# A two-layer block kernel whose last stage takes its bias in 512-column matmuls, works by half chunks and stands inside the attention block

## The chip, the cores and the metric

The kernel runs as one program on one core of a Trainium2 chip. The metric is the device time of that program in microseconds, the median of several runs; lower is better. The core has a matrix engine (TensorE, PE in the rows), three engines for elementwise work (VectorE or DVE, ScalarE or ACT, GpSimd or POOL), one that issues transfers (SyncE or SP), an on-chip memory of 128 partitions, and PSUM: eight banks of 512 words per partition, into which TensorE writes and which VectorE and ScalarE read.

## The reference

The input is x of 4 x 1024 x 256. Four blocks follow one another, each of the form x = x + layernorm(block(layernorm(x))): attention with 16 heads of 16 and an output product, a mixture of experts, attention with keys and values that all heads share, and a spectral filter. Only the last two matter here:

```python
def _layernorm(x, axis=-1, eps=1e-05):
    m = jnp.mean(x, axis=axis, keepdims=True)
    v = jnp.var(x, axis=axis, keepdims=True)
    return (x - m) / jnp.sqrt(v + eps)

def _L1_ffn_ref(x, w_freq_real, w_freq_imag, bias):
    w = jax.lax.complex(w_freq_real, w_freq_imag)
    x_freq = jnp.fft.fft(x, axis=-1)
    y_freq = jnp.einsum('bnd,do->bno', x_freq, w)
    y = jnp.real(jnp.fft.ifft(y_freq, axis=-1))
    return y + bias

x = x + _layernorm(_L1_attn_ref(_layernorm(x, axis=-1), ...), axis=-1)
x = x + _layernorm(_L1_ffn_ref(_layernorm(x, axis=-1), ...), axis=-1)
```

The filter is linear over the last axis, so the kernel folds both transforms and the weights into one real 256 x 256 matrix (`m.fold`), and the spectral block is one product with it plus the bias.

## The kernel before

The 4096 tokens are 32 tiles of 128, in 8 chunks of 4 tiles. x stays on the chip (`m.x`). Attention runs in 32 halves (16 groups of four heads, two halves of 512 queries each). `attention` writes one program per engine by hand; the engines meet only at semaphores, and each executes its instructions in the order written. In a half, TensorE computes scores S (for the maxima) and transposed scores, ScalarE takes the exponentials, TensorE multiplies them with V (`pv`), ScalarE copies the result (`take_out`), TensorE transposes it back (`out_item`), and VectorE divides by the sums into `m.z` (`out`).

The spectral stage (`spectral`) follows attention of layer 1. Per chunk c it needs: layernorm of z (the attention's output), addition to x, layernorm of that (`xln`), then:

- `turn(c)` on TensorE: 8 transposes of `xln` into two PSUM banks (0 and 1, or 2 and 3);
- `copy_xt(c)` on ScalarE: those two banks into `xt`;
- `product(c)` on TensorE: for each of 4 tiles a bias matmul (a row of ones against the bias, split in a high and a low row, 33 rows, type fp32r) that starts a 256-column half bank, and two fp32 matmuls with `m.fold`; two banks (4 and 5, or 6 and 7);
- `y_part(c)` on VectorE: mean and variance of the 4 tiles, from PSUM;
- `take_rstd` on GpSimd: four operations of 128x4, minus mean, variance + eps, power -1/2, and their product (the shift);
- `y_norm(c)` on ScalarE: four activations with that scale and shift, PSUM to `yn`;
- `add(c)` on VectorE: x + yn, over the whole chunk; then SyncE stores the chunk.

TensorE's order is turn 0, and then for each c: turn c+1, product c. ScalarE's is copy 0, copy 1, and then y_norm c, copy c+2. VectorE's is y_part c, add c-1. Product c waits for copy c and for y_norm c-2, whose banks it takes over.

The layernorms ahead of the product are made in three ways. Chunks 0 to 5 (`front`) are made by GpSimd during attention, from half 8 on, in three steps each over three halves. Chunk 6 is made by VectorE with two calls on GpSimd ("early", in attention's last half). Chunk 7, whose attention ends last, is made in the stage itself by VectorE: z statistics, z normalisation, addition, x statistics, x normalisation. GpSimd also prepares the two bias rows once ("bias", at the start of layer 1's attention).

The stage is a block of its own: attention's block ends with a barrier of all engines, and `last["run"]()` opens the next.

Of the kernel before, what the change touches and what calls it, by code (L numbers as in the profile page):

```python
# [32 lines left out]
P = 128  # L33
# [595 lines left out]
def attention(nc, m, layer, stacks, nxt, max_dram, loads=None, io=None):  # L629
# [12 lines left out]
    with ExitStack() as ctx:  # L642
# [116 lines left out]
        def _(sp):  # L759
# [33 lines left out]
            loop(sp, period)  # L793

        @block.gpsimd
        def _(pool):
# [42 lines left out]
            nxt["gpsimd"](pool, "early")  # L839

        @block.tensor
        def _(pe):
# [101 lines left out]
            loop(pe, period)  # L944

        @block.scalar
        def _(act):
# [41 lines left out]
            loop(act, period, per=TURNS)  # L989

        @block.vector
        def _(dve):
# [37 lines left out]
            loop(dve, period, chain, 1)  # L1030

# [474 lines left out]
def spectral(nc, m, ctx, io, out):  # L1506
# [9 lines left out]
    def sem(name):  # L1516
        return ctx.enter_context(nc.semaphore(f"spec_{name}"))

    z_stats, z_rstd, x_stats, x_rstd, y_stats, y_rstd = (
        sem("z_stats"), sem("z_rstd"), sem("x_stats"), sem("x_rstd"), sem("y_stats"), sem("y_rstd"))  # L1520
# [5 lines left out]
    W = CHUNK * D  # L1526

# [18 lines left out]
    yn = [tiles(m.scratch[:, i * W:(i + 1) * W]) for i in range(2)]  # L1546
    xt = [m.scratch[:, (2 + i) * W:(3 + i) * W].rearrange("p (c t) -> p c t", c=KC) for i in range(2)]
# [4 lines left out]
    bn = [sb(f"bn{i}", [P, 2, CHUNK, 6]) for i in range(3)]  # L1552
    mv = [sb(f"mv{i}", [P, 2, CHUNK, 2]) for i in range(3)]
    var = [sb(f"var{i}", [P, CHUNK]) for i in range(3)]
    minus_mean = sb("minus_mean", [P, CHUNK])
    rstd = [sb(f"rstd{i}", [P, 2, CHUNK]) for i in range(3)]
    shift = sb("shift", [P, 2, CHUNK])
    front_mean, front_rstd = sb("front_mean", [P, CHUNK]), sb("front_rstd", [P, CHUNK])
    bias = sb("bias", [LOW_ROW + 1, D])
    bias_parts = sb("bias_parts", [LOW_ROW + 1, D], F32R)  # L1560
# [9 lines left out]
    def gpsimd(pool, part="rest", c=None, stage=None):  # L1570
# [45 lines left out]
        def take_rstd(k, par, stats, ready, count):  # L1616

            pool.wait_ge(stats, count)
            ge(pool, ready, count - 1)
            if k == 2:  # L1620
                pool.tensor_tensor(minus_mean[:, :], mv[k][:, par, :, 0], m.minus_one[:, :], ALU.mult)  # L1621
            then(pool.tensor_tensor(var[k][:, :], mv[k][:, par, :, 1], m.eps[:, :], ALU.add))  # L1622
            last = pool.tensor_tensor(rstd[k][:, par, :], var[k][:, :], m.minus_half[:, :], ALU.pow)  # L1623
            if k == 2:
                then(last)
                ge(pool, y_normal, count - 2)
                last = pool.tensor_tensor(shift[:, par, :], minus_mean[:, :], rstd[k][:, par, :], ALU.mult)  # L1627
            last.then_inc(ready, 1)

        def y_part(c):  # L1630
            take_rstd(2, c % 2, y_stats, y_rstd, c + 1)

        if part == "bias":
            pool.memset(ones[:, :].bitcast(F32), 1.0)
            pool.memset(bias[:, :], 0.0).then_inc(bias_cleared, 1)
            pool.wait_ge(bias_loaded, 32)
            none = m.zeros[0:LOW_ROW + 1, :].rearrange("p (o n) -> p o n", o=1).to_broadcast(
                [LOW_ROW + 1, D // BLOCK, BLOCK])
            then(pool.tensor_tensor(bias_parts[:, :].rearrange("p (o n) -> p o n", n=BLOCK),
                                    bias[:, :].rearrange("p (o n) -> p o n", n=BLOCK), none, ALU.add))  # L1640
            low = slice(LOW_ROW, LOW_ROW + 1)
            then(pool.tensor_tensor(bias_parts[low, :], bias[low, :], bias_parts[low, :].bitcast(F32), ALU.subtract))
        elif part == "front":
            front(c, stage)
        elif part == "early":
            take_rstd(0, 0, z_stats, z_rstd, 1)
            take_rstd(1, 0, x_stats, x_rstd, 1)
        else:
            take_rstd(0, 1, z_stats, z_rstd, 2)
            y_part(0)  # L1650
            take_rstd(1, 1, x_stats, x_rstd, 2)
            for c in range(1, CHUNKS):
                y_part(c)

    def tensor(pe):
# [23 lines left out]
        turn(0)  # L1679
        for c in range(CHUNKS):  # L1680
            if c + 1 < CHUNKS:
                turn(c + 1)
            product(c)

    def scalar(act):
        def copy_xt(c):
            act.wait_ge(xt_full, c + 1)
            ge(act, y_full, c - 1)
            act.copy(xt[c % 2], m.psum[:, XT_BANK + 2 * (c % 2):XT_BANK + 2 * (c % 2) + 2, :]).then_inc(xt_ready, 1)  # L1689

        def y_norm(c):
            act.wait_ge(y_rstd, c + 1)
            ge(act, res_ready, c - 1)
            bank = Y_BANK + 2 * (c % 2)
            for t in range(CHUNK):
                ins = act.activation(yn[c % 2][:, t, :], m.psum[:, bank + t // 2, (t % 2) * D:(t % 2 + 1) * D],  # L1696
                                     ACT.Identity, scale=rstd[2][:, c % 2, t:t + 1], bias=shift[:, c % 2, t:t + 1])
# [3 lines left out]
        copy_xt(1)  # L1701
        for c in range(CHUNKS):
            y_norm(c)
            if c + 2 < CHUNKS:
                copy_xt(c + 2)

    def vector(dve, part="rest"):
        def statistics(k, par, src, done):
            for t in range(CHUNK):
                ins = dve.bn_stats(bn[k][:, par, t, :], src(t))  # L1710
            dve_chain.then(ins)
            for t in range(CHUNK):
                ins = dve.bn_aggr(mv[k][:, par, t, :], bn[k][:, par, t, :])  # L1713
            ins.then_inc(done, 1)

        def normalise(k, par, out, src):
            for t in range(CHUNK):
                ins = dve.tensor_scalar(out(t), src(t), mv[k][:, par, t, 0:1], rstd[k][:, par, t:t + 1],
# [3 lines left out]
        def z_part(c):  # L1722
            statistics(0, c % 2, lambda t: z_chunk(c)[:, :, t, :], z_stats)

        def x_part(c):
            dve.wait_ge(z_rstd, c - FRONTS + 1)
            dve_chain.then(normalise(0, c % 2, lambda t: zn[:, t, :].rearrange("p (g n) -> p g n", g=G),
                                     lambda t: z_chunk(c)[:, :, t, :]))
            dve_chain.then(dve.tensor_tensor(x_chunk(c), x_chunk(c), zn, ALU.add))
            statistics(1, c % 2, lambda t: x_chunk(c)[:, t, :], x_stats)  # L1730

        def x_norm(c):
            dve.wait_ge(x_rstd, c - FRONTS + 1)
            normalise(1, c % 2, lambda t: xln[c][:, t, :], lambda t: x_chunk(c)[:, t, :]).then_inc(xln_ready, 1)

        def y_part(c):
            dve.wait_ge(y_full, c + 1)
            bank = Y_BANK + 2 * (c % 2)
            statistics(2, c % 2, lambda t: m.psum[:, bank + t // 2, (t % 2) * D:(t % 2 + 1) * D], y_stats)

        def add(c):
            dve.wait_ge(y_normal, c + 1)
            dve.tensor_tensor(x_chunk(c), x_chunk(c), yn[c % 2], ALU.add).then_inc(res_ready, 1)  # L1743

        if part == "early":
            z_part(CHUNKS - 2)
            x_part(CHUNKS - 2)
            x_norm(CHUNKS - 2)
            return
        z_part(CHUNKS - 1)  # L1750
        y_part(0)
        x_part(CHUNKS - 1)
        for c in range(1, CHUNKS):
            y_part(c)
            if c == 1:
                x_norm(CHUNKS - 1)
            add(c - 1)
        add(CHUNKS - 1)

    def sync(sp, part="rest"):  # L1760
# [5 lines left out]
        out_view = out.rearrange("(c t p) d -> c p t d", p=P, t=CHUNK)  # L1766
        for c in range(CHUNKS):
            sp.wait_ge(res_ready, c + 1)
            sp.dma_start(out_view[c], x_chunk(c)).then_inc(stored, 16)
        sp.wait_ge(stored, 16 * CHUNKS)  # L1770

    def run():
        with nc.Block() as block:  # L1773
            @block.gpsimd
            def _(pool):
                gpsimd(pool)

            @block.tensor
            def _(pe):
                tensor(pe)  # L1780

            @block.scalar
            def _(act):
                scalar(act)

            @block.vector
            def _(dve):
                vector(dve)

            @block.sync  # L1790
            def _(sp):
                sync(sp)

    return {"gpsimd": gpsimd, "vector": vector, "sync": sync, "run": run}


def build(nc, io, out):
# [5 lines left out]
    with ExitStack() as ctx:  # L1803
# [59 lines left out]
```

## Time and profile before

| | us |
|---|---|
| median of 3 runs | 1984.11 (1983.59 to 1984.18) |
| the profiled execution | 1983.18 |
| its span, first to last instruction | 1981.4 |
| TensorE busy | 1902.1 (96%) |
| VectorE busy | 1611.0 (81%) |
| ScalarE busy | 1281.4 (65%) |
| GpSimd busy | 408.0 (21%) |

The rows of a trace count from the span's start. A busy time of TensorE is modelled (matmuls are pipelined), so the pace of matmuls is read from their starts, not from their durations. The chain of waits goes back from the last instruction: at each step to what released it, or to the instruction before it on its engine; "issue" in it is time for which the profile shows no cause.

### The profile page before, as it was taken

The numbers are of one execution on the slowest core, as the hardware profiler recorded it, in microseconds if no ns is written. First come the engines' busy times: TensorE is split into PE (matmuls) and PEld (weight loads), VectorE is DVE, ScalarE is ACT, GpSimd is POOL, SyncE is SP. The second block draws the span as 40 slices with busy tenths as digits, with TensorE's granted clock in tenths as the row PEclk, the third lists the DMA queues.
The fourth block names the chain that finished last, engine by engine and source line by source line (L and its number), as shares of the span: only waits on it lengthen the run. The fifth ranks groups of instructions, "written<-read, shape, count | busy, mean of one in ns | idle before, by whom it ended". The sixth has DMA issues, their size and how long they took to land. (4 is left out here: it accounts for less than half of the span.)

```text
span 1981.4 us, 37152 instructions
## 1 busy us (share of the span) xinstructions
PE 1902.1 (96%) x10704; PEld 890.8 (45%) x10704; DVE 1611.0 (81%) x2367; ACT 1281.4 (65%) x2473; POOL 408.0 (21%) x781
## 2 busy tenths in 40 slices
PE   7899999999999999899999989999999999999997
PEld 6733333333333333377777643333333333333344
DVE  7599999999999998167887748999999999999834
ACT  3337777777777777733333232777777777777763
POOL 2100000000000000134443300000454154245413
PEclk9969999999999999989999995999999999999999
DMA  6732112211111221000000152121122112112002
GB/s 230 239 93 43 35 35 38 54 34 34 42 34 35 38 54 29 1 1 1 0 0 0 47 152 50 37 41 34 34 48 43 35 37 39 34 34 48 12 2 85
DMA packets 82939, 93.28 MB, mean 47 GB/s; under 512 B 38960, under 2 KB 51898, under 8 KB 82874
## 3 DMA queue, kind: packets, MB, share of 16 engines
q1 hardware_dynamic: 81920, 91.70, 19.7%
q10 hardware_dynamic: 960, 0.85, 0.1%
q8 instruction: 30, 0.49, 0.1%
q14 instruction: 29, 0.24, 0.0%
HBM read 60.49 MB, written 32.01 MB: 47 GB/s over the span
## 5 line engine op out<-in xcount | busy, mean ns | idle before, releaser
L973 ACT ACTIVATE scratch<-psum 128x512 f32<-128x512 f32 x2048 | 1067.1, 603 | 367.8 <-PE psum L904 366.9
L1015 DVE TENSOR_REDUCE minus_max<-psum 128x1 f32<-128x1024 f32 x1024 | 1205.9, 1219 | 116.1 <-PE psum L852 115.9
L904 PE MATMUL psum<-q_stack,k_stack 50*128 50x512 f32 x2048 | 800.0, 465 | 3.2 <-DVE minus_max L1015 0.4
L852 PE MATMUL psum<-k_stack,q_stack 48*128 48x512 f32 x2048 | 695.6, 454 | 17.3 <-PEq L605 10.3
L852 PEld LDWEIGHTS psum<-k_stack,q_stack 48*128 48x128 f32 x2048 | 320.2, 191 | 527.7 <-DVE minus_max L1015 483.2
L878 PE MATMUL psum<-scratch,v_group 128*32 128x512 f32 x4096 | 547.9, 607 | 7.1 <-ACT scratch L958 2.0
L904 PEld LDWEIGHTS psum<-q_stack,k_stack 50*128 50x128 f32 x2048 | 334.7, 185 | 190.6 <-ACT scratch L973 158.1
L819 POOL TENSOR_TENSOR max_parts<-turned,zeros 128x32 fp32r<-128x32 f32 x64 | 16.3, 254 | 871.4 <-DVE turned L1021 871.4
L878 PEld LDWEIGHTS psum<-scratch,v_group 128*32 128x32 f32 x4096 | 82.5, 108 | 140.4 <-ACT scratch L973 75.2
L1428 DVE SCALAR_TENSOR_TENSOR scratch<-psum,v_res,scratch 128x256 f32<-128x256 f32 x256 | 107.6, 477 | 46.6 <-issue 22.3
L1194 PE MATMUL psum<-k_stack,x_pieces 128*128 128x512 f32 x256 | 106.1, 414 | 0.0
L1196 PE MATMUL psum<-k_stack,x_pieces 128*128 128x512 f32 x256 | 102.3, 400 | 0.0
L1195 PE MATMUL psum<-q_stack,x_pieces 128*128 128x512 f32 x256 | 101.5, 396 | 0.0
L458 DVE TENSOR_TENSOR scratch<-psum,scratch 128x1024 fp32r<-128x1024 f32 (+1 forms) x32 | 34.5, 1086 | 59.6 <-ACT scratch L473 59.3
L805 POOL COPY v_group<-v_res 128x512 f32<-128x512 f32 (+1 forms) x32 | 19.5, 613 | 291.9 <-PE psum L878 240.3
L473 ACT CAST scratch<-psum 128x1024 fp32r<-128x1024 f32 (+1 forms) x32 | 28.6, 904 | 71.4 <-PE psum L542 27.9
L1285 ACT ACTIVATE v_res<-x_res,v_res 128x256 f32 (+1 forms) x32 | 17.5, 594 | 87.1 <-POOL v_res L1147 87.1
L1001 DVE RECIPROCAL inverse<-psum 128x16 f32<-128x16 f32 x64 | 16.5, 258 | 56.1 <-PE psum L866 56.1
L1196 PEld LDWEIGHTS psum<-k_stack,x_pieces 128*128 128x128 f32 x256 | 49.0, 191 | 11.2
L866 PEld LDWEIGHTS psum<-ident,scratch 128*128 128x128 f32 x256 | 27.2, 142 | 59.2 <-ACT scratch L973 50.3
L1194 PEld LDWEIGHTS psum<-k_stack,x_pieces 128*128 128x128 f32 x256 | 49.3, 193 | 9.8 <-issue 0.5
L1195 PEld LDWEIGHTS psum<-q_stack,x_pieces 128*128 128x128 f32 x256 | 49.3, 192 | 9.3
(157 smaller groups left out, 1431.2 us busy)
## 6 DMA issues: line engine op xcount, KB each, us to landing
q_stack<-q_parts SPq DMA_DIRECT2D x384, 64.0 KB, 2.1
k_stack<-k_parts SPq DMA_DIRECT2D x192, 128.0 KB, 4.2
q_parts<-scratch SPq DMA_DIRECT2D x16, 1024.0 KB, 4.2
k_parts<-scratch SPq DMA_DIRECT2D x8, 1024.0 KB, 4.2
x_res<-in_x SPq DMA_DIRECT2D x8, 512.0 KB, 6.9
q_stack<-max_parts SPq DMA_DIRECT2D x256, 4.0 KB
out<-x_res SPq DMA_DIRECT2D x8, 512.0 KB, 2.9
expert_w_sb<-in_expert_w SPq DMA_DIRECT2D x2, 1024.0 KB
```

The source lines that it names most:

```text
L458: dve.tensor_tensor(parts[i][r, 1, 0:blocks[i], :], in_psum(i), parts[i][r, 0, 0:blocks[i], :].bitcast(F32), ALU.subtract).then_inc(low[i], 1)
L473: act.copy(parts[i][r, 0, 0:blocks[i], :], in_psum(i)).then_inc(high[i], 1)
L852: ins = pe.matmul(m.psum[:, S_BANK + 2 * slot + kh, :], m.q_stack[rows, half_r % 4, pair, t * P:(t + 1) * P], m.k_stack[rows, half_r // 2 ...
L866: ins = pe.transpose(m.psum[:, out_bank(r), t * P:(t + 1) * P], zt[(r - 1) % 2][:, t * P:(t + 1) * P], m.ident[:, :])
L878: ins = pe.matmul(m.psum[h * VW:(h + 1) * VW, PV_BANK, :], m.v_group[:, r // 2 % 2, s, h, :], probs[s % P_SLOTS][:, h, :], start=(s == 0), ...
L904: pe.matmul(m.psum[:, bank, :], m.k_stack[rows, r // 2 % 2, h // 2, s * P:(s + 1) * P], m.q_stack[rows, r % 4, h // 2, :], start=True, sto ...
L973: act.activation(probs[s % P_SLOTS][:, h, :], m.psum[:, st_ring(r, i)[0], :], ACT.Exp, scale=SCALE).then_inc(exp_done, 1)
L1015: dve.tensor_reduce(m.minus_max[:, par, unit:unit + 1], banks, AX.XY, ALU.max, negate=True).then_inc(item_done, 1)
L1194: pe.matmul(dst, x_high[par][:, k, t, :], w[0], start=(k == 0), stop=False)
L1195: pe.matmul(dst, x_high[par][:, k, t, :], w[1], start=False, stop=False)
L1196: ins = pe.matmul(dst, x_low[par][:, k, t, :], w[0], start=False, stop=(k == KC - 1))
L1428: dve.scalar_tensor_tensor(out=y[par][:, t, :], in0=m.psum[:, E_BANK + use_bank(s, t), half * D:(half + 1) * D], scalar=weights[:, par, t, ...
```

## The change

Layer 0 is not touched. Five things are changed in the spectral stage:

1. The bias. `bias_parts` holds the bias twice side by side (512 columns), and a product begins with two bias matmuls of 512 columns, one for each bank, in place of four of 256 among the others.
2. Halves. What follows the product (`y_full`, statistics, GpSimd's part, `y_norm`, `add`, the store) goes by half chunks of two tiles, one PSUM bank each; there are 16 units u, with a ring of 4 for the small buffers and `yn`.
3. GpSimd's part. VectorE now makes minus mean and variance + eps itself, with two `tensor_scalar` operations behind its aggregation (`parts`); GpSimd is left with the power and the multiplication (`scale_and_shift`).
4. Chunk 7. Its two normalisations go from VectorE to ScalarE (`z_norm` behind copy 1, `x_norm` behind copy 3).
5. The place. There is no second block: each engine's part is appended to its program in layer 1's attention block. TensorE's is cut in three: turn 0 ahead of attention's last output transposes, turn 1 and product 0 behind them, the rest after the last output has been taken. Attention's last output goes to bank 6 instead of 2, and `xt` has memory of its own instead of a part of `scratch`.

```diff
-            return {HALVES - 1: S_BANK, HALVES: S_BANK + 2}.get(r, ST_BANK + OUT_PLACE % ST_BANKS)
+            return {HALVES - 1: S_BANK, HALVES: ST_BANK + 2 if shared else S_BANK + 2}.get(r, ST_BANK + OUT_PLACE % ST_BANKS)
...
                     if s == 0 and 0 <= r - 1 < HALVES:
                         pv(J, r - 1, KT - 1)
+                    if shared and r == HALVES and s == 0:
+                        pe.wait_ge(out_done, HALVES - 1)
+                        nxt["tensor"](pe, "turn")
                     if s == OUT_STEP and r > 0:
                         out_item(J, r)
...
             loop(pe, period)
+            if shared:
+                pe.wait_ge(scaled, 1)
+                nxt["tensor"](pe, "first")
+                pe.wait_ge(out_done, HALVES)
+                nxt["tensor"](pe, "rest")
...
             loop(dve, period, chain, 1)
+            if shared:
+                dve.wait_ge(out_done, HALVES)
+                nxt["vector"](dve, "rest")
...
+        def scale_and_shift(spread, count, scale, var, shift, mean, scaled):
+
+            pool.wait_ge(spread, count)
+            then(pool.tensor_tensor(scale, var, m.minus_half[:, 0:var.shape[-1]], ALU.pow))
+            pool.tensor_tensor(shift, mean, scale, ALU.mult).then_inc(scaled, 1)
...
         def product(c):
-            ge(pe, y_normal, c - 1)
+            ge(pe, y_normal, 2 * (c + 1) - RING)
             pe.wait_ge(xt_ready, c + 1)
+            for i in range(2):
+                pe.matmul(m.psum[:, Y_BANK + (2 * c + i) % RING, :], ones[:, :], bias_parts[:, :],
+                          start=True, stop=False)
             for t in range(CHUNK):
-                dst = m.psum[:, Y_BANK + 2 * (c % 2) + t // 2, (t % 2) * D:(t % 2 + 1) * D]
-                pe.matmul(dst, ones[:, :], bias_parts[:, :], start=True, stop=False)
+                dst = m.psum[:, Y_BANK + (2 * c + t // HALF) % RING, t % HALF * D:(t % HALF + 1) * D]
                 for k in range(KC):
                     ins = pe.matmul(dst, xt[c % 2][:, k, t * P:(t + 1) * P], m.fold[:, k, :],
-                                    start=False, stop=(k == KC - 1))
-            ins.then_inc(y_full, 1)
+                                    start=False, stop=(k == KC - 1 and t % HALF == HALF - 1))
+                if t % HALF == HALF - 1:
+                    ins.then_inc(y_full, 1)
+        if part == "turn":
+            turn(0)
+        elif part == "first":
+            turn(1)
+            product(0)
+        else:
+            for c in range(1, CHUNKS):
+                if c + 1 < CHUNKS:
+                    turn(c + 1)
+                product(c)
...
         copy_xt(0)
         copy_xt(1)
+        z_norm()
         for c in range(CHUNKS):
-            y_norm(c)
+            y_norm(2 * c)
+            y_norm(2 * c + 1)
             if c + 2 < CHUNKS:
                 copy_xt(c + 2)
+            if c == 1:
+                x_norm()
...
+        def parts(var, mean, mv, done):
+
+            dve.tensor_scalar(mean, mv[:, :, 0], -1.0, 0.0, ALU.mult, ALU.add)
+            dve.tensor_scalar(var, mv[:, :, 1], EPS, 1.0, ALU.add, ALU.mult).then_inc(done, 1)
...
+        z_part(LAST)
         y_part(0)
+        y_part(1)
+        dve.wait_ge(z_normal, 1)
+        x_part(LAST)
+        add(0)
+        for u in range(2, UNITS):
+            y_part(u)
+            add(u - 1)
+        add(UNITS - 1)
...
-        for c in range(CHUNKS):
-            sp.wait_ge(res_ready, c + 1)
-            sp.dma_start(out_view[c], x_chunk(c)).then_inc(stored, 16)
+        for u in range(UNITS):
+            sp.wait_ge(res_ready, u + 1)
+            sp.dma_start(out_view[u], m.x[:, u * HALF:(u + 1) * HALF, :]).then_inc(stored, 16)
...
             attention(nc, m, 1, stacks[1], last, max_dram)
-            last["run"]()
```

On TensorE, from the last P·V matmuls of attention (`scratch`, `v_group`) to the first product; before:

```order
L878 MATMUL psum<-scratch,v_group 32x512 x3
L866 MATMUL psum<-ident,scratch 128x128 [waits zt_ready_1]
L866 MATMUL psum<-ident,scratch 128x128 x3
L642 UNCONDITIONAL_BRANCH
L1778 UNCONDITIONAL_BRANCH [waits barrier_Pool_Activation_PE_DVE_SP_release]
L1664 MATMUL psum<-ident,v_res 128x128 [waits spec_front_ready]
L1664 MATMUL psum<-ident,v_res 128x128 x7
L1664 MATMUL psum<-ident,v_res 128x128 [waits spec_front_ready]
L1664 MATMUL psum<-ident,v_res 128x128 x7
L1673 MATMUL psum<-spec_bias_parts,spec_ones 128x256 [waits spec_xt_ready]
L1675 MATMUL psum<-fold,scratch 128x256 x2
```

and now:

```order
L881 MATMUL psum<-scratch,v_group 32x512 x3
L1690 MATMUL psum<-ident,v_res 128x128 [waits spec_front_ready,out_done_1]
L1690 MATMUL psum<-ident,v_res 128x128 x7
L869 MATMUL psum<-ident,scratch 128x128 [waits zt_ready_1]
L869 MATMUL psum<-ident,scratch 128x128 x3
L1690 MATMUL psum<-ident,v_res 128x128 [waits spec_front_ready,scaled_1]
L1690 MATMUL psum<-ident,v_res 128x128 x7
L1698 MATMUL psum<-spec_bias_parts,spec_ones 128x512 [waits spec_xt_ready]
L1698 MATMUL psum<-spec_bias_parts,spec_ones 128x512
L1703 MATMUL psum<-fold,spec_xt 128x256 x8
```

Turn 0 (L1664, now L1690) has moved ahead of attention's output transposes (L866, now L869), the barrier is gone, and the four bias matmuls of a product have become two at its start.

On VectorE, one unit of the work behind the product; before, a chunk:

```order
L1710 BN_STATS spec_bn<-psum 128x6 [waits spec_y_full]
L1710 BN_STATS spec_bn<-psum 128x6 x3
L1713 BN_AGGR spec_mv<-spec_bn 128x2 [waits spec_dve_steps]
L1713 BN_AGGR spec_mv<-spec_bn 128x2 x3
L1743 TENSOR_TENSOR x_res<-x_res,scratch 128x1024 [waits spec_y_normal]
```

and now, a half chunk:

```order
L1763 BN_STATS spec_y_bn<-psum 128x6 [waits spec_y_full]
L1763 BN_STATS spec_y_bn<-psum 128x6
L1766 BN_AGGR spec_y_mv<-spec_y_bn 128x2 [waits spec_dve_steps]
L1766 BN_AGGR spec_y_mv<-spec_y_bn 128x2
L1771 TENSOR_SCALAR spec_y_mean<-spec_y_mv 128x2 [waits spec_dve_steps]
L1772 TENSOR_SCALAR spec_y_var<-spec_y_mv 128x2
L1799 TENSOR_TENSOR x_res<-x_res,scratch 128x512 [waits spec_y_normal]
```

The statistics go by two tiles, two small operations stand behind the aggregation, with a wait for it on the same engine, and the addition (L1743, now L1799) covers half as many words.

## Rows read from the trace of the kernel before

**Rows 1.** Stretches of the tail: length, busy time of each engine (count), PEclk, DMA

```profile
1915.00:1919.00 4.00, 2.60 (x20) 2.15 (x20) 2.47 (x10) 1.11 (x3) 0.17 (x1) 1.00 0.00 0
1919.10:1970.30 51.20, 49.41 (x208) 33.12 (x208) 24.87 (x80) 19.70 (x35) 19.03 (x31) 1.00 0.19 63
...
1975.00:1981.00 6.00, 0.00 (x0) 0.00 (x0) 1.23 (x1) 1.78 (x4) 0.00 (x0) 0.50 0.38 128
```

**Rows 2.** Waits from 1914 us on: total us, times, longest

```profile
ACT scratch L1696 <- POOL spec_shift L1627: 35.9, 8, 9.2
...
PEld psum L1673 <- issue: 11.2, 31, 1.2
```

**Rows 3.** Chain of waits, the stage's start: start us, us, what

```profile
1916.94 1.08 PE psum L1664 x8
...
1918.04 1.02 ACT scratch L1689
...
1919.10 0.38 PE psum L1673
...
1920.55 0.31 PE psum L1673
1920.86 1.06 PE psum L1675 x4
```

**Rows 4.** Timeline, attention's end: start us, us, engine and operation, [idle before]

```profile
1913.43 1.07 PE L878 MATMUL psum<-scratch,v_group 128*32 128x512 f32 x8 [0.95 <-ACT scratch L973]
1914.56 0.59 ACT L958 COPY scratch<-psum 128x512 f32<-128x512 f32 x1 [1.19 <-PE psum L878]
...
1915.20 0.66 PE L866 MATMUL psum<-ident,scratch 128*128 128x128 f32 x4 [0.71 <-ACT scratch L958]
1915.89 0.26 DVE L1001 RECIPROCAL inverse<-psum 128x16 f32<-128x16 f32 x1 [3.12 <-PE psum L866]
```

**Rows 5.** Chain of waits, a loop of two chunks, a turn, and the end

```profile
1937.71 1.44 DVE spec_bn L1710 x4
...
1939.16 0.39 DVE spec_mv L1713 x4
...
1939.62 1.09 POOL spec_minus_mean L1621
...
1942.03 0.21 POOL spec_shift L1627
...
1942.73 1.47 ACT scratch L1696 x3
...
1945.24 0.35 PE psum L1673
...
1950.78 0.87 PE psum L1664 x8
...
1969.19 1.07 PE psum L1675 x4
...
1976.81 1.23 DVE x_res L1743
```

**Rows 6.** Timeline of TensorE in layer 0's projection, fp32r matmuls of 256 and 512 columns

```profile
61.69 3.04 PE L542 MATMUL psum<-wv_parts,x_parts 128*128 128x256 f32 x24
64.56 2.92 PE L542 MATMUL psum<-x_parts,wq_parts 128*128 128x512 f32 x12
```

**Rows 7.** Groups by line and shape: busy us, mean ns, idle before

```profile
L1146 POOL TENSOR_TENSOR v_res<-v_res,minus_half 128x2 f32<-128x2 f32 x48 | 33.9, 707 | 3.8
```

**Rows 8.** Line 1673: duration ns min/median/max, first and last start

```profile
L1673 PEld LDWEIGHTS psum<-spec_bias_parts,spec_ones x32: 182/183/183, 1919.1 to 1968.8; 33*128 33x128 f32 x32
```

**Rows 9.** DMA issues: count, KB each, median us to landing

```profile
out<-x_res SPq DMA_DIRECT2D x8, 512.0 KB, 2.9
```

**Rows 10.** Timeline of GpSimd at the start of layer 1's attention

```profile
1201.11 0.72 POOL L1642 TENSOR_TENSOR spec_bias_parts<-spec_bias,spec_bias_parts 1x256 fp32r<-1x256 f32 x1
1210.23 0.26 POOL L819 TENSOR_TENSOR max_parts<-turned,zeros 128x32 fp32r<-128x32 f32 x1 [8.40 <-DVE turned L1021]
```

More of the change, by code:

```diff
@@ L839, in _ @@
             nxt["gpsimd"](pool, "early")
+            nxt["gpsimd"](pool)
         @block.tensor
@@ L1526, in spectral @@
     W = CHUNK * D
+    HALF = CHUNK // 2
+    UNITS, RING = 2 * CHUNKS, 4
+    LAST = CHUNKS - 1
     def tiles(words):
@@ L1638, in gpsimd @@
                 [LOW_ROW + 1, D // BLOCK, BLOCK])
-            then(pool.tensor_tensor(bias_parts[:, :].rearrange("p (o n) -> p o n", n=BLOCK),
-                                    bias[:, :].rearrange("p (o n) -> p o n", n=BLOCK), none, ALU.add))
             low = slice(LOW_ROW, LOW_ROW + 1)
-            then(pool.tensor_tensor(bias_parts[low, :], bias[low, :], bias_parts[low, :].bitcast(F32), ALU.subtract))
+            for t in range(HALF):
+                words = slice(t * D, (t + 1) * D)
+                then(pool.tensor_tensor(bias_parts[:, words].rearrange("p (o n) -> p o n", n=BLOCK),
+                                        bias[:, :].rearrange("p (o n) -> p o n", n=BLOCK), none, ALU.add))
+                then(pool.tensor_tensor(bias_parts[low, words], bias[low, :], bias_parts[low, words].bitcast(F32),
+                                        ALU.subtract))
         elif part == "front":
@@ L1645, in gpsimd, with tensor @@
         elif part == "early":
-            take_rstd(0, 0, z_stats, z_rstd, 1)
-            take_rstd(1, 0, x_stats, x_rstd, 1)
-        else:
[L1649 to L1655, printed above, removed]
+            z_scale(1)
+            x_scale(1)
+        else:
+            z_scale(2)
+            y_scale_of(0)
+            y_scale_of(1)
+            x_scale(2)
+            for u in range(2, UNITS):
+                y_scale_of(u)
+    def tensor(pe, part):
         def turn(c):
@@ L1722, in z_part @@
         def z_part(c):
-            statistics(0, c % 2, lambda t: z_chunk(c)[:, :, t, :], z_stats)
+            statistics(bn[0], mv[0], [z_chunk(c)[:, :, t, :] for t in range(CHUNK)])
+            parts(var[0][:, :], mean[0][:, :], mv[0], z_spread)
         def x_part(c):
-            dve.wait_ge(z_rstd, c - FRONTS + 1)
-            dve_chain.then(normalise(0, c % 2, lambda t: zn[:, t, :].rearrange("p (g n) -> p g n", g=G),
-                                     lambda t: z_chunk(c)[:, :, t, :]))
@@ L1729, in x_part @@
[L1729 to L1748, printed above, removed]
+            dve_chain.then(dve.tensor_tensor(x_chunk(c), x_chunk(c), zn, ALU.add))
+            statistics(bn[1], mv[1], [x_chunk(c)[:, t, :] for t in range(CHUNK)])
+            parts(var[1][:, :], mean[1][:, :], mv[1], x_spread)
@@ new lines, in y_part, with add @@
+        def y_part(u):
+            dve.wait_ge(y_full, u + 1)
+            ring = u % RING
+            statistics(y_bn[:, ring], y_mv[:, ring],
+                       [m.psum[:, Y_BANK + ring, t * D:(t + 1) * D] for t in range(HALF)])
+            parts(y_var[:, ring, :], y_mean[:, ring, :], y_mv[:, ring], y_spread)
+        def add(u):
+            dve.wait_ge(y_normal, u + 1)
+            x = m.x[:, u * HALF:(u + 1) * HALF, :]
+            dve.tensor_tensor(x, x, yn[u % RING], ALU.add).then_inc(res_ready, 1)
@@ L1749, in vector @@
+        if part == "early":
+            c = LAST - 1
+            z_part(c)
+            dve.wait_ge(z_scaled, 1)
+            dve_chain.then(normalise(0, lambda t: zn[:, t, :].rearrange("p (g n) -> p g n", g=G),
+                                     lambda t: z_chunk(c)[:, :, t, :]))
+            x_part(c)
+            dve.wait_ge(x_scaled, 1)
+            normalise(1, lambda t: xln[c][:, t, :], lambda t: x_chunk(c)[:, t, :]).then_inc(xln_ready, 1)
             return
-        z_part(CHUNKS - 1)
+        z_part(LAST)
```

134 lines of the change are left out of this document (60 added, 74 removed).

## The prediction

> **What bounds the kernel now.** I read four views: the stretches of the tail with the granted clock, the waits, the chain of waits, the timeline. Nothing that the change touches runs before the last exponentials of layer 1 except two GpSimd operations (below), so only the span from 1913 us to the end is at stake: 68 of 1981.4 us. In it the reader is to see three stages. (a) A head: the last P·V matmuls end at 1913.43 + 1.07 = 1914.50 [rows 4], but the first transposes of the spectral stage start at 1916.94 and the first bias matmul at 1919.10 [rows 3]. (b) The product phase, 1919.10 to 1970.28: 51.2 us in which TensorE is busy for 49.4 at a granted clock of 1.00, its 2.4 GHz level [rows 1]. The long wait of ScalarE for GpSimd's shift, 35.9 us in eight [rows 2], is idle time of an engine that TensorE feeds; but the chain leaves TensorE once every two chunks. In [rows 5] a product ends just before its statistics at 1937.71, and the next but one starts at 1945.24 only after statistics, GpSimd, normalisation and the next copy: a loop of 7.56 us, in which one product of 5.48 and two turns of 0.87 (7.22) fit, so TensorE idles about 0.35 us per two chunks and more at the start. (c) A drain: the last product ends at 1969.19 + 1.07 and its modelled tail, 1970.28, the last addition at 1976.81 + 1.23 = 1978.04 [rows 5], the store 3.36 later at 1981.4.
>
> **The change part by part.**
>
> *Head.* Before, the first turn stands in a second block, behind the barrier. After, turn 0 stands behind the last P·V matmul and ahead of attention's last output transposes. Its waits are met: GpSimd made the first front chunk in halves 8 to 10 of 32, and the output count that it asks for is that of the half before the last. So it starts at 1914.50. Queued behind it on TensorE are the output transposes, whose input is copied at 1914.56 + 0.59 = 1915.15 [rows 4]: 1914.50 + 1.08 (turn, [rows 3]) = 1915.58, + 0.66 (output transposes, [rows 4]) = 1916.24, + 0.87 (turn 1, [rows 5]) = 1917.1. The copy of turn 0 takes ScalarE from 1915.6 for 1.02 [rows 3] and ends sooner, so product 0 starts at 1917.1 and not at 1919.10: 2.0 us. The output transposes end about 0.4 later than before, which moves the last chunk's z statistics, not TensorE: the rest of TensorE's program waits for that output only at 1922. I take 2.0; the bounds are 1.0 (the copy and the turn after it in series, as in [rows 3]) and 2.4 (the whole 1914.50 to 1916.94).
>
> *Bias.* A product was 4 x (0.31 bias + 1.06 for two fp32 matmuls) = 5.48 [rows 3]. Eight 256-column fp32 matmuls stay: 4.24. The bias becomes two 512-column matmuls of the same fp32r kind. Elsewhere fp32r streams 24 of 256 columns in 64.56 - 61.69 = 2.87 us (0.12 each), and 12 of 512 columns in 0.229 each (until 67.31, where the next group starts) [rows 6]. So of the 0.31, 0.19 is not streaming but the change of weights, as long as the weight load of 0.183 [rows 8]. Lower end: both loads hidden, 2 x 0.229 = 0.46. Upper end: both shown, 0.84; the farthest, no gain per column, 1.24. I take one load shown, 0.65, since the second matmul has the first to hide behind, as the 512-column rows hide theirs. A product is then 4.89, 0.59 less.
> Weighed against this: the Trainium skill ("TensorE: Matmul & The Clock Gate", "Part 3: Packing small matmuls — row/col tiling") lets a weight load overlap a running matmul only when their row groups differ. The weight load waits [rows 2] say that the bias load stands idle 11.2 / 31 = 0.36 us each time, which fits. By that rule the second load would show as well, and the sum would be 8 x 0.19 = 1.5 us longer, 1972.5, inside my own range; the 512-column rows, whose loads hide in the same row groups, speak against it.
>
> *The loop in halves.* Each bank of two tiles is now handed on by itself: per half two statistics (1.44 / 2 = 0.72), two aggregations (0.39 / 2 = 0.20), two tensor_scalar operations of 128x2 on VectorE, which the trace does not have: each lies between the pace of an aggregation, 0.10 [rows 5], and the 0.26 of a reciprocal of 128x16 [rows 4]. I take 0.22 for the pair, near the aggregation, which also writes 128x2; the bounds are 0.2 and 0.52. GpSimd: a power of 128x2, 0.71 [rows 7] and one multiplication, 0.21, where the four of now take from 1939.62 to 1942.03 + 0.21 = 1942.24, 2.62 us, since the first stands for 1.09 behind VectorE's addition [rows 5]. ScalarE: two activations at 1.47 / 3 = 0.49 [rows 5], 0.98. With hand-overs (0.02 to 0.08 each in the chain) that makes 1.2 + 1.06 + 1.0 = 3.3 from the end of a product to its normalised second half, and 1.02 + 0.14 more for the copy that lets the next but one product go: 4.5. Added, if a 0.64 addition on VectorE stands ahead of GpSimd's power as now: 5.1. There is room for 0.87 + 4.89 + 0.87 = 6.6. So the loop falls behind TensorE, and TensorE itself is the next limit.
> The phase is then 8 x 4.89 + 6 x 0.87 = 44.3 against 51.2: 6.8 us less, of which 8 x 0.59 = 4.7 is bias and 2.1 stalls (51.2 less 8 x 5.48 + 6 x 0.87 = 49.1).
>
> *Moved to ScalarE.* The normalisation of the last chunk's z and x, 4 activations each (1.96), leaves VectorE. ScalarE has 4 x 0.49 + 1.02 = 2.98 of 5.8 us per chunk to do, so it has room; queued behind the first are the normalisations of chunk 0 and the copy of chunk 2. Counting through: chunk 0's second half ends at 1922.0, statistics 1923.2, GpSimd behind VectorE's full-width x addition (1.23, the shape of [rows 5]) until 1925.4, ScalarE 1926.4, copy 1927.5, and product 2 is due at 1928.6. Product 3 is the tight one: its copy stands behind three halves and ends within some 0.5 us of its due time. Without that cover each is worth at most 1 us, once.
>
> *Drain.* 1970.28 to 1978.04 is 7.76. After: statistics, aggregation and the small pair 1.2, GpSimd 1.06, ScalarE 1.0, addition 1.23 / 2 + 0.03 = 0.65: 3.9. Gain 3.8; between 3.0 (the addition ahead stands in GpSimd's way) and 4.2.
>
> *Store.* 16 stores of 256 KB in place of 8 of 512 KB, which take 2.9 us to land [rows 9]. Only the last counts. If its time is all latency, nothing is won; if half of it goes, 1.4 at most. I take 0.6.
>
> *Elsewhere.* GpSimd prepares the bias rows twice as wide: two operations of 0.72 more in 1201.11 to 1210.23, where it waits anyway for the first row maxima [rows 10]: 7.6 us of cover for 1.6. If that were gone, layer 1 would start 1.6 later.
>
> *Sum.* 2.0 + 6.8 + 3.8 + 0.6 = 13.2 off a span of 1981.4: 1968.2. The profiled execution took 1983.18 (1.78 around the span): 1970.0. The median of the runs, 1984.11, lies 0.93 above it: 1970.9, rounded to 1971.
>
> **The rivals.**
> A. TensorE stays the limit but the wide bias gains nothing (1.24 per chunk): 1971 + 4.7 = 1975.7. For it: the 0.31 is longer than any 256-column fp32r row. Against: the 512-column pace.
> B. The halves are no shorter than wholes, because small operations and hand-overs set their time: the loop stays 7.56, two chunks take 7.56 + 4.89 = 12.45, the drain keeps 7.76. Then 4.89 + 7 x 6.22 = 48.4, gain 2.8 and 2.0 for the head: 1979.3. Against: the power of 128x2 at 0.71, and statistics that go by the tile.
> C. The other side: TensorE's clock falls to its 1.2 GHz level in the stage. The rows show 0.50 once TensorE has nothing to do [rows 1]; at half rate the 44.3 us become 88.6, and the time 2015. It decides from about 17 us spent at that level, where the gain of 13.2 and 4 more are used up. Against: the gap that closes, 1915 to 1919, was the emptiest one, and the clock stayed at 1.00 through it.
> D. The change doesn't do what it says: turn 0 is held, and the head gains nothing: 1973.
>
> **How the numbers follow.** My forecast 0.68 (own range 1968.5 to 1974, which takes in D), A 0.20, B 0.07, C 0.02; 0.03 for what I don't see in the 1913 us before. The low end 1967.5 is both weight loads hidden (1.5), the store gaining 1.4 and the head 2.4; the high end 1977 is A with the lower drain gain. About 0.2% (4 us) is what a measurement can tell from no change: faster than 1980.1 holds in all but C, a part of B and the unseen: 0.95, same 0.03, slower 0.02.
>
> **What would show it.** Right: first bias matmul near 1917; products 5.7 to 5.8 us apart with no idle TensorE between; 3.8 to 4.2 us from the last matmul to the last addition. Wrong: bias pairs of 1.2 (A); TensorE waiting for ScalarE's copy in every chunk (B); a granted clock of 0.50 before the last product (C); a gap between the last P·V and turn 0 (D).

## The result and the profile after

The changed kernel takes 1965.49 us in the median of 6 runs (1961.34 to 1967.42), the kernel before 1983.85 in 6 runs beside them (1979.00 to 1984.63). The ratio is 0.9908, 95% interval 0.9896 to 0.9920: faster by 18.4 us, where 13.2 were forecast. The time lies 2.0 us below the range.

The profiled execution of the changed kernel has a span of 1959.5 us against 1981.4. The stage is measured here from the start of attention's last P·V matmuls, because the 1910 us in front vary from execution to execution: the last P·V starts at 1913.43 before [rows 4] and at 1908.39 after, and between 1908.4 and 1918.7 over all kernels of this study, with the same code on TensorE up to there. That part of the difference, 5.0 us of these two executions, is not put down to the change. Each kernel has one trace; where kernels share the code of a part, their traces agree (the first row of the table is 3.33 in six of them). The stage itself:

| us | before | after | gain | forecast |
|---|---|---|---|---|
| last P·V to first bias matmul | 5.67 | 3.33 | 2.3 | 2.0 |
| first bias matmul to end of the last product | 51.2 | 40.4 | 10.8 | 6.8 |
| to the end of the last addition | 7.8 | 4.8 | 3.0 | 3.8 |
| to the end of the span | 3.36 | 2.63 | 0.7 | 0.6 |
| sum | 68.0 | 51.1 | 16.9 | 13.2 |

TensorE's timeline, from the last P·V to the start of product 3, the fourth (start, us, operation, [idle before]), answers to [rows 3, 4]:

```profile
1908.39 1.06 PE L881 MATMUL psum<-scratch,v_group 128*32 128x512 f32 x8 [0.95 <-ACT scratch L984]
1909.38 1.09 PE L1690 MATMUL psum<-ident,v_res 128*128 128x128 f32 x8
1910.31 0.60 PE L869 MATMUL psum<-ident,scratch 128*128 128x128 f32 x4
1910.75 1.04 PE L1690 MATMUL psum<-ident,v_res 128*128 128x128 f32 x8
1911.72 0.73 PE L1698 MATMUL psum<-spec_bias_parts,spec_ones 33*128 33x512 f32 x2
1912.38 3.72 PE L1703 MATMUL psum<-fold,spec_xt 128*128 128x256 f32 x16
1915.94 1.04 PE L1690 MATMUL psum<-ident,z_res 128*128 128x128 f32 x8
1916.90 0.73 PE L1698 MATMUL psum<-spec_bias_parts,spec_ones 33*128 33x512 f32 x2
1917.56 3.72 PE L1703 MATMUL psum<-fold,spec_xt 128*128 128x256 f32 x16
1921.12 1.04 PE L1690 MATMUL psum<-ident,z_res 128*128 128x128 f32 x8
1922.09 0.73 PE L1698 MATMUL psum<-spec_bias_parts,spec_ones 33*128 33x512 f32 x2
...
1927.88 0.46 PE L1698 MATMUL psum<-spec_bias_parts,spec_ones 33*128 33x512 f32 x1 [0.54 <-ACT spec_xt L1723]
```

Turn 0 stands right behind the P·V, and TensorE shows no idle time until product 3, which waits 0.54 us for ScalarE's copy. Two products are 5.18 apart (1911.72 to 1916.90). Within that, read from starts: the bias pair 0.66, the sixteen records of the eight fp32 matmuls 3.56 (1917.56 to 1921.12), the turn 0.97.

The waits since 1909 us (total us, times, longest) and the stretches (columns as in [rows 1]) answer to [rows 1, 2]:

```profile
ACT scratch L1744 <- POOL spec_y_shift L1642: 15.5, 13, 2.6
...
PEld psum L1703 <- issue: 2.9, 8, 0.4
...
PEld psum L1698 <- issue: 1.9, 7, 0.7
```

```profile
1911.72:1952.09 40.37, 39.83 (x193) 31.66 (x192) 31.54 (x125) 24.38 (x43) 20.49 (x33) 1.00 0.25 84
```

TensorE is busy for 39.83 of 40.37 us at its 2.4 GHz level; ScalarE's wait for GpSimd has fallen from 35.9 to 15.5 us. The weight loads (PEld) now stand idle before the first load of the fold (8 times, 2.9 us in all) and before the bias load (7 times, 1.9 us), where the bias load alone stood idle 31 times and 11.2 us before. The chain's end, and three rows of the timeline beside it:

```profile
1951.83 0.61 DVE x_res L1799
1952.44 0.68 DVE spec_y_bn L1763 x2
...
1953.74 0.70 POOL spec_y_scale L1641
...
1954.48 0.63 POOLq L642
...
1955.13 0.56 ACT scratch L1744
...
1956.18 0.69 DVE x_res L1799
```

```profile
1953.07 0.20 POOL L1642 TENSOR_TENSOR spec_y_shift<-spec_y_mean,spec_y_scale 128x2 f32<-128x2 f32 x1
...
1954.35 0.69 DVE L1799 TENSOR_TENSOR x_res<-x_res,scratch 128x512 f32<-128x512 f32 x1 [0.69 <-ACT scratch L1744]
1954.52 0.58 POOL L1642 TENSOR_TENSOR spec_y_shift<-spec_y_mean,spec_y_scale 128x2 f32<-128x2 f32 x1
```

The last product ends at 1952.09, but the last statistics start only when VectorE has finished the addition of half 13 (1951.83 to 1952.44). GpSimd's multiplication behind the last power takes 0.58 beside VectorE's addition of half 14; the one before it, with no addition beside it, took 0.20. The stores land faster, and the row answers to [rows 9]:

```profile
out<-x_res SPq DMA_DIRECT2D x16, 256.0 KB, 2.1
```

### The profile page after: what moved, and what is told of

It reads as the page before. It is cut to its first block and busy times, and to the rows that moved or that the text cites. A ratio compares the mean times of both kernels' runs of the same rounds, so it can differ in the third digit from the quotient of the medians.

```text
span 1959.5 us, 37159 instructions
## 1 busy us (share of the span) xinstructions
PE 1888.0 (96%) x10688; PEld 887.2 (45%) x10688; DVE 1615.2 (82%) x2407; ACT 1286.0 (66%) x2481; POOL 409.6 (21%) x783
## 5 line engine op out<-in xcount | busy, mean ns | idle before, releaser
L1212 PEld LDWEIGHTS psum<-k_stack,x_pieces 128*128 128x128 f32 x256 | 48.6, 190 | 10.8
L869 PEld LDWEIGHTS psum<-ident,scratch 128*128 128x128 f32 x256 | 27.1, 141 | 57.6 <-ACT scratch L984 50.3
```

The lines of the kernel that those rows point to most:

```text
L869: ins = pe.transpose(m.psum[:, out_bank(r), t * P:(t + 1) * P], zt[(r - 1) % 2][:, t * P:(t + 1) * P], m.ident[:, :])
L1212: ins = pe.matmul(dst, x_low[par][:, k, t, :], w[0], start=False, stop=(k == KC - 1))
```

## The experiments

Why did the product phase give 10.8 us and not 6.8? The first three runs take the changed kernel and change only the bias.

**Interleaved.** The bias goes back to four matmuls of 256 columns among the others; all else stays.

```diff
-            for i in range(2):
-                pe.matmul(m.psum[:, Y_BANK + (2 * c + i) % RING, :], ones[:, :], bias_parts[:, :], ...)
             for t in range(CHUNK):
...
+                pe.matmul(dst, ones[:, :], bias_parts[:, 0:D], start=True, stop=False)
```

> The changed kernel with the bias back in its old form: four 256-column matmuls among the products, everything else as changed. The two kernels' traces give 5.48 us for a product before and 4.32 after. Theory 1 (a change between the fp32r bias and the fp32 product costs about 0.33 us each time, partly shown at the fp32 matmul behind it): product 5.48, chunks 6.35 apart, 8 x 1.16 = 9.3 us slower than the changed kernel, about 1975. Theory 2 (the fp32 matmuls are faster for another reason, as xt in memory of its own): product 4 x 0.31 + 3.67 = 4.9, 4.6 us slower, about 1970. In both, whatever it keeps over the kernel before is what halves, GpSimd's part and the place are worth.

Median 1975.29 (5 runs), ratio to before 0.9962 (0.9946 to 0.9978). The product phase takes 49.3 us, the chunks stand 6.37 apart, and TensorE never waits for a copy. So 8.9 of the 10.8 us are the bias, and the other 1.9 the stalls that the kernel before had. TensorE and its weight loads (PEld) in the timeline:

```profile
1913.80 0.38 PE L1699 MATMUL psum<-spec_bias_parts,spec_ones 33*128 33x256 f32 x1
...
1914.11 0.73 PEld L1701 LDWEIGHTS psum<-fold,spec_xt 128*128 128x128 f32 x4
1914.11 1.13 PE L1701 MATMUL psum<-fold,spec_xt 128*128 128x256 f32 x4
1915.17 0.18 PEld L1699 LDWEIGHTS psum<-spec_bias_parts,spec_ones 33*128 33x128 f32 x1 [0.33 <-issue]
1915.17 0.38 PE L1699 MATMUL psum<-spec_bias_parts,spec_ones 33*128 33x256 f32 x1
1915.48 0.73 PEld L1701 LDWEIGHTS psum<-fold,spec_xt 128*128 128x128 f32 x4
1915.49 1.13 PE L1701 MATMUL psum<-fold,spec_xt 128*128 128x256 f32 x4
```

A tile, from one bias matmul to the next, takes 1.37. The bias load does not run ahead: it stands idle for 0.33 and then starts together with its matmul, and so does the fold load 0.31 behind it.

**Four in front.** The four 256-column matmuls stand at the product's start.

```diff
-            for i in range(2):
-                pe.matmul(m.psum[:, Y_BANK + (2 * c + i) % RING, :], ones[:, :], bias_parts[:, :], ...)
...
             for t in range(CHUNK):
+                pe.matmul(dst_of(t), ones[:, :], bias_parts[:, 0:D], start=(t % HALF == 0), stop=False)
+            for t in range(CHUNK):
```

> The changed kernel with the bias in four 256-column matmuls, but all four at the product's start. Theory 1 (a change of kind costs, the number of bias matmuls doesn't): 4 x 0.12 + 0.2, product 4.32 to 4.4, the changed kernel's time within 1 us. Rival (each bias matmul pays for a weight load of its own, 0.31): product 4.9, 4.6 us slower, about 1970.

Median 1967.26 (4 runs), ratio 0.9914 (0.9897 to 0.9932); phase 40.4, chunks 5.18 apart, as in the changed kernel. The width of the bias matmul is worth nothing here; what counts is that bias matmuls stand together.

**128 rows.** Interleaved again, with 128 rows of ones and bias, the bias being zero in all but two of them.

```diff
-    bias_parts = sb("bias_parts", [LOW_ROW + 1, HALF * D], F32R)
-    ones = sb("ones", [LOW_ROW + 1, P], F32R)
+    bias_parts = sb("bias_parts", [P, HALF * D], F32R)
+    ones = sb("ones", [P, P], F32R)
...
```

> As e1, four interleaved 256-column bias matmuls, but with 128 rows (zeros beyond the two) in place of 33, so that bias and product use the same rows of the array. Theory 1a (it is the change between fp32r and fp32 that costs): as e1, product 5.48, about 1975. Theory 1b (a load of other row groups can't be hidden): the cost goes, 0.12 to 0.15 a bias, product 4.2 to 4.3, about 1965.

Median 1962.60 (4 runs), ratio 0.9892 (0.9875 to 0.9909). Four interleaved matmuls per product are now no worse than two in front: a tile takes 0.98 in place of 1.37. Chunks stand 4.81 apart and the phase takes 39.4, with a stall of 1.59 before product 3. The loads run ahead without idle time:

```profile
1918.29 0.19 PEld L1699 LDWEIGHTS psum<-spec_bias_parts,spec_ones 128*128 128x128 f32 x1
1918.32 0.47 PE L1699 MATMUL psum<-spec_bias_parts,spec_ones 128*128 128x256 f32 x1
1918.51 0.74 PEld L1701 LDWEIGHTS psum<-fold,spec_xt 128*128 128x128 f32 x4
1918.62 1.02 PE L1701 MATMUL psum<-fold,spec_xt 128*128 128x256 f32 x4
1919.27 0.19 PEld L1699 LDWEIGHTS psum<-spec_bias_parts,spec_ones 128*128 128x128 f32 x1
1919.30 0.47 PE L1699 MATMUL psum<-spec_bias_parts,spec_ones 128*128 128x256 f32 x1
```

So a change to 33 rows and back costs 1.37 - 0.98 = 0.39, about the length of two weight loads (0.18 and 0.19), which suggests that both stand in the open. Before there were four such changes in a product, now there is one.

**64 rows.** The same with 64.

```diff
-    ones = sb("ones", [LOW_ROW + 1, P], F32R)
+    ones = sb("ones", [64, P], F32R)
...
```

> The changed kernel with four interleaved 256-column bias matmuls per product, as in the run with 33 rows (a tile 1.37 us: 0.31 bias and 1.06 for the two fp32 matmuls) and the run with 128 rows (0.98 a tile), but with 64 rows of ones and bias (31 of them zero). Theory 1b as far as it goes (a weight load of another row count than its neighbours isn't hidden): any count below 128 shows the load, so 1.37 a tile, products 5.49, phase 49.3 us. Rival (only a count that doesn't fill a half of the array, as 33, is dear): 0.98 a tile, products 3.9, phase 39.4. Between them, about 1.2, if only one of the two loads at a switch shows.

One run, 1976.93; tiles 1.37 apart, phase 49.25, and the idle 0.33 before each bias load is back. 64 rows are no better than 33.

**Only the bias.** The kernel before, with the two 512-column matmuls in front of each product; it keeps whole chunks and the block of its own.

```diff
+            for i in range(2):
+                pe.matmul(m.psum[:, Y_BANK + 2 * (c % 2) + i, :], ones[:, :], bias_parts[:, :], start=True, stop=False)
             for t in range(CHUNK):
...
-                pe.matmul(dst, ones[:, :], bias_parts[:, :], start=True, stop=False)
```

> The kernel before with one edit: two 512-column bias matmuls at the product's start. Theory 1: product 4.32, and since the loop of 7.56 us through statistics, GpSimd, normalisation and copy stays, two chunks take 7.56 + 4.32 = 11.9 in place of 13.1; phase 4.32 + 7 x 5.95 = 46.0 in place of 51.2, 5.2 us faster than before, about 1979. Theory 2: product 0.66 + 4.24 = 4.9, two chunks 12.45, 2.8 us faster, about 1981.

Median 1978.85 (6 runs, 1973.36 to 1980.18), ratio 0.9963 (0.9945 to 0.9981). The phase is 46.2, 5.0 shorter than before, not 8.9: two chunks take 11.9, the loop's 7.5 and one product, so TensorE waits for ScalarE's copy. In the profiled execution (1979.00) the head was 1.1 longer than before, because the 16 transposes took 3.35 (1.94 before, with the same code): the granted clock was 0.78 on average in that stretch, and 0.50 in each of the three microseconds from 1917 to 1920.

```profile
1913.00:1920.00 7.00, 5.12 (x29) 3.68 (x29) 2.47 (x10) 1.65 (x4) 1.21 (x2) 0.78 0.00 0
1920.00:1966.00 46.00, 40.02 (x192) 31.72 (x192) 24.74 (x79) 19.28 (x34) 17.99 (x30) 1.00 0.21 70
```

**Whole chunks.** The changed kernel with all its parts but the halves; the buffers and loops that follow from the line shown change with it.

```diff
-    UNITS, RING = 2 * CHUNKS, 4
+    UNITS, RING = CHUNKS, 2
...
```

> The changed kernel with statistics, GpSimd's part, normalisation, addition and store by whole chunks again; bias, place, GpSimd's two operations as changed. From the rows of the kernel before: drain 1.44 + 0.39 + 0.25 + 0.07 + 1.02 + 0.3 + 1.93 + 1.23 = 6.6 in place of 4.78; store 3.36 in place of 2.63; the loop is 6.6 - 1.2 + 1.1 = 6.5 us against room for 0.87 + 4.32 + 0.87 = 6.06, so TensorE idles about 0.5 per two chunks: phase 41 to 43. Stage from the last P.V 54.5 to 56 in place of 51.1. Rival (halves help the drain alone): phase 40.4, stage 53.7.

Median 1978.25 (10 runs, 1972.23 to 1981.77), ratio 0.9966 (0.9951 to 0.9980). The expectation failed: the phase is 49.1, the drain 7.7. TensorE's timeline and the stretches around the first stall:

```profile
1924.94 3.72 PE L1702 MATMUL psum<-fold,spec_xt 128*128 128x256 f32 x16
1928.50 1.04 PE L1689 MATMUL psum<-ident,z_res 128*128 128x128 f32 x8
1930.91 0.70 PE L1697 MATMUL psum<-spec_bias_parts,spec_ones 33*128 33x512 f32 x2 [1.37 <-ACT spec_xt L1721]
1931.54 5.41 PE L1702 MATMUL psum<-fold,spec_xt 128*128 128x256 f32 x16
```

```profile
1929.00:1931.00 2.00, 0.63 (x6) 0.42 (x5) 1.93 (x11) 1.77 (x3) 1.19 (x3) 1.00 0.00 0
...
1933.00:1934.00 1.00, 1.00 (x4) 0.82 (x3) 0.00 (x0) 0.80 (x2) 0.17 (x1) 0.50 0.96 330
```

Three times TensorE waits 1.37 us for ScalarE's copy (4.1 us), and three times the granted clock falls to 0.50, the 1.2 GHz level, in the product behind the stall (in the second and third, from 1946 to 1948 and from 1960 to 1962), which takes 5.41 in place of 3.72 (5.1 us more in all). GpSimd's power takes 1.91 beside VectorE's addition, where it was put at 1.02, and the loop is longer than the room that the product and two turns leave. In this execution, the slowest of the ten, the halves were worth 63.4 - 51.1 = 12.3 us of stage, 5.1 of them by the clock; by the medians 12.8. But four of the ten runs took 1972.23 to 1973.79 and six 1978.22 to 1981.77. Only the slowest has a trace; whether the clock held in the four, which lie 6.7 to 8.3 above the changed kernel's median, is not shown.

**Turn 0 late.** Turn 0 behind attention's output transposes, still in the same block.

```diff
-                    if shared and r == HALVES and s == 0:
-                        pe.wait_ge(out_done, HALVES - 1)
-                        nxt["tensor"](pe, "turn")
...
             if shared:
+                pe.wait_ge(out_done, HALVES - 1)
+                nxt["tensor"](pe, "turn")
```

> The changed kernel with turn 0 behind attention's last output transposes, still without the barrier. Theory (the early turn hides behind the copy of the last output): the output transposes end about 2.4 us after the last P.V begins, turn 0 stands behind them, its copy and turn 1 behind that: first bias 4.6 us after the last P.V begins, where the changed kernel has 3.33 and the kernel before 5.67. Rival (it is the barrier alone): 3.3 to 3.5.

One run, 1969.57. The first bias matmul comes 4.41 after the last P·V, against 3.33 and 5.67: of the head's 2.3 us, 1.1 is the earlier turn, and the other 1.3 is left for the barrier that is gone.

**GpSimd's four operations.** Minus mean and variance + eps go back to GpSimd, per half.

```diff
+            pool.tensor_tensor(y_mean[:, r, :], y_mv[:, r, :, 0], m.minus_one[:, 0:HALF], ALU.mult)
+            then(pool.tensor_tensor(y_var[:, r, :], y_mv[:, r, :, 1], m.eps[:, 0:HALF], ALU.add))
...
```

> The changed kernel with GpSimd's four operations per half again (minus mean, variance + eps, power, product, each 128x2) and without VectorE's two. Theory (TensorE is the limit in the phase, only the drain sees it): phase 40.4 as in the changed kernel, drain 4.78 + 2 x 0.2 of GpSimd - 0.25 of VectorE, 4.9 to 5.6 if VectorE's addition stands in the way of the first one. Rival (GpSimd's part sets the loop): TensorE waits for the copy in every chunk, phase over 43.

One run, 1972.17. Phase 40.6 (0.2 more, in the stall before product 3, 0.78 now), drain 5.2 (0.4 more): having the two operations on VectorE is worth 0.6 us, two thirds of it at the end, where nothing hides them.

**128 rows in pairs, and the last addition held.** The wide pair with 128 rows; VectorE adds half 14 only when GpSimd has finished half 15.

```diff
-    bias_parts = sb("bias_parts", [LOW_ROW + 1, HALF * D], F32R)
-    ones = sb("ones", [LOW_ROW + 1, P], F32R)
+    bias_parts = sb("bias_parts", [P, HALF * D], F32R)
+    ones = sb("ones", [P, P], F32R)
...
+            if u == UNITS - 1:
+                dve.wait_ge(y_scaled, UNITS)
             add(u - 1)
```

> The changed kernel with two edits: the bias matmuls have 128 rows (zeros beyond the two) in place of 33, still two of 512 columns; and in the last half VectorE's addition of the half before waits until GpSimd is done. Theory (loads of 33 rows can't be hidden between 128-row ones; VectorE's addition holds GpSimd's last product up for 0.38): product 4.1 to 4.2 in place of 4.32, phase 39.0 to 39.8, drain 4.4 in place of 4.78; 1.2 to 1.8 us faster than the changed kernel. Rival (nothing is left of the rows' cost once there is one pair per chunk): phase 40.4.

Median 1964.09 (4 runs), ratio 0.9906 (0.9889 to 0.9923); stage 49.7 against 51.1. Chunks stand 4.80 apart, and the drain is 4.36: with the addition out of the way, GpSimd's multiplication at the end takes 0.20 again. A part is given back in a stall of 1.63 before product 3, for ScalarE's copy; the product behind it stayed at full pace.

```profile
1932.53 0.70 PE L1698 MATMUL psum<-spec_bias_parts,spec_ones 128*128 128x512 f32 x2 [1.63 <-ACT spec_xt L1723]
...
1958.26 0.20 POOL L1642 TENSOR_TENSOR spec_y_shift<-spec_y_mean,spec_y_scale 128x2 f32<-128x2 f32 x1
```

**Chunk 7's x later.** The same, with the statistics and the normalisation of chunk 7's x one chunk later.

```diff
             y_part(u)
+            if u == 4:
+                x_part(LAST)
...
```

> The version of before (128 rows of bias, the last half's addition behind GpSimd) had one stall of 1.63 us before product 3, whose copy on ScalarE stood behind VectorE's addition and statistics of chunk 7's x. Here VectorE does the addition of x behind the first two halves as before, but its statistics, GpSimd's part and ScalarE's normalisation of chunk 7 come one chunk later (behind half 4's statistics). Theory (the stall is that queue on VectorE): product 3 starts without it, chunks 4.8 apart throughout, phase 39.6 - 1.6 = 38.0, stage from the last P.V 48.1. Rival (VectorE has no room for 2.1 us more in any later chunk either): the stall comes back before product 4 or 5 with 1 us or more, phase 39 to 39.6, stage 49 to 49.7. The median moves by 1.6 us at most, which its spread will not tell from none.

Median 1965.04 (5 runs), ratio 0.9905 (0.9890 to 0.9921). The rival holds: product 3 starts on time, but product 4 waits.

```profile
1938.11 0.70 PE L1699 MATMUL psum<-spec_bias_parts,spec_ones 128*128 128x512 f32 x2 [1.31 <-ACT spec_xt L1724]
```

The phase is 39.4, 0.2 better than in the run before. In these two places chunk 7's work cost a stall of 1.63 and of 1.31; VectorE is busy for 27.3 of the 34 us from 1920 to 1954, which leaves, as an estimate, 0.9 per chunk of 4.80 for work of 2.1. The three versions with 128 rows are 1.2 to 1.7 us shorter than the changed kernel in the stage, but their medians (1962.6 to 1965.0) can't be told from its 1965.49.

## Why the prediction missed, and where it held

*Bias: the step that failed.* "Eight 256-column fp32 matmuls stay: 4.24." The eight matmuls stay, but not their time: they take 3.56. The 1.06 per tile [rows 3] held not only two fp32 matmuls (3.56 / 4 = 0.89) but also 0.17 that belongs to the change of rows and went with the interleaved bias. A change to 33 rows and back costs 0.39 in all, and I charged one load of 0.19, wholly inside the 0.31. Where the two loads stand in these rows is not settled: with 128 rows the bias matmul still starts 0.30 ahead of the fold's (1918.32 to 1918.62), and it is the 1.06 that falls to 0.68 (1918.62 to 1919.30). The change at the start of a product now falls in a chunk of 5.18 where I forecast 4.89 + 0.87 = 5.76: 8 x 0.58 = 4.6 us, more than the whole surplus of the stage (3.7). (From start to start the turn takes 0.97; the 0.87 came from the chain.) The check by counts: 6.37 - 3 x 0.39 = 5.20 with one change, 6.37 - 4 x 0.39 = 4.81 with none; 5.18 and 4.80 were measured.
The rows could have told it in part: the pace of fp32r matmuls [rows 6] was in hand, but for the fp32 ones I took the sum of a line, and not the loads between them, though the 0.36 idle before each bias load [rows 2] was quoted in the same part. My range varied the bias pair and never the 4.24. Its low end was also added up wrongly: of the store's 1.4, 0.6 stood in the forecast already, so the terms named give 1968.2, not 1967.5.

*The rule weighed there.* The runs with 128 rows show loads that run ahead of matmuls in the same rows of the array, without idle time; with 33 and 64 rows they stand 0.33 idle. By one line of the Trainium skill ("TensorE: Matmul & The Clock Gate", "Part 3: Packing small matmuls — row/col tiling") a load overlaps a running matmul only if its row group differs. For 128-row loads behind 128-row matmuls the trace disagrees with that line, for those of 33 or 64 rows among 128-row matmuls it agrees in effect; the measurement decides. My 0.65 for the pair came out (0.66), with some luck: a pair of 128 rows, without any change, still takes 0.55, not 0.46.

*Loop in halves: held.* 1.9 us of stalls gone, of 2.1 forecast. That it is the halves that make the loop shorter than TensorE's work is shown by the run with whole chunks, where TensorE waits. What I undervalued is what the halves are worth once the product is short: 12 us in the one execution traced, 5 of them by the clock, not 2.1 and the drain.

*Moved to ScalarE: held, though not as counted.* Product 3 was the tight one and waits 0.54 us; I had its copy within 0.5 of its due time and no loss in the sum. Product 3 starts 16.16 after the first bias matmul, where products 5.76 apart would have made it due at 17.3: at my pace there would have been 1.1 to spare, and it is the shorter product that brings the wait.

*Head: held.* 2.3 against 2.0. Turn 0 started 0.99 after the last P·V, so rival D did not happen.

*Drain: too large.* 3.0 where I took 3.8, at the low bound. The reason that I gave for that bound, an addition in GpSimd's way, accounts for 0.38 (the multiplication takes 0.58; with the addition held back, 0.20). Another addition holds back the last statistics by 0.26, which I had not named; most of the rest are hand-overs of 0.02 to 0.07 in the chain, which my sum left out. The Trainium skill ("SBUF — State Buffer", "SBUF: two separate sides") has VectorE and GpSimd exclude one another on ports that they share; 0.58 beside the addition and 0.20 without it fit that. The small pair (0.25 for 0.22) and the power (0.70 for 0.71) were right.

*Store: held.* 0.73 against 0.6, which was a choice between 0 and 1.4; landing fell from 2.9 to 2.1.

*Elsewhere: held.* GpSimd's four bias operations end 6.75 us before it can take up the first row maxima.

*Rivals.* A went the other way: bias matmuls in front gain more, though not for their width. B didn't happen. C didn't happen either, but the clock fell in two other kernels of the study. (Its 17 us are work at full pace, which at half rate would last 34.)

*The sum.* 13.2 + 4.6 for the product + 0.3 for the head + 0.1 for the store - 0.8 for the drain - 0.6 for the stall at product 3 = 16.8, and 16.9 were measured. The medians differ by 18.4; the 1.5 left over lies within the interval of the ratio (2.4 us to each side) and in front of the stage.

*Open.* What makes the clock fall. With whole chunks it fell behind each of three stalls of 1.37; behind stalls of 1.63 and 1.31 with 128-row bias, and of 1.41 and 1.63 in the run with only the bias changed, it did not; and in the head of that last run it fell behind the gap between blocks that the kernel before, with the same code there, came through at 1.00 [rows 1].

## What to carry to other kernels

Before a matmul is priced as cheap, read the weight-load rows around it. Here one of 33 or 64 rows among neighbours of 128 cost about two loads more, 0.39 us, and a part of that stood in the neighbour's time. Put such matmuls together, or fill them up with zero rows to the full 128. Take the pace of the matmuls that stay from a stretch without the operation that goes.

## What the runs showed that I had not expected

- Rows of zeros make a matmul cheaper: with 128 rows a tile takes 0.98 us, with 33 or 64 rows 1.37.
- More can be lost behind a stall of TensorE than in it: 1.37 us of waiting were followed, three times in one execution, by a product 1.69 us longer, at the 1.2 GHz level. Why it happened there and not behind stalls as long is open.
- GpSimd's power of 128x4 took 1.91 to 1.97 us beside VectorE's 1024-word addition in the run with whole chunks, and 1.01 where no such addition ran.
